# Two transformer layers on one core: Q made in halves in the transposes' PSUM bank, a third tile turned by VectorE, and one small factor moved to ScalarE

## The chip, the cores and the metric

The kernel runs on one core of one Trainium2 chip. The metric is the device time of one execution in microseconds (us); lower is better. A difference of some 2% is about what a measurement of this kernel can tell from none.

## The reference, cut to what matters

The input X is (2, 1024, 128). Two layers follow one another, each an attention and a feed-forward part with layer norms and residuals. Only the first attention is touched by the change; its time is about two thirds of the whole.

```python
Q = einsum('bse,hec->bhsc', X, Wq) + bq      # 16 heads, c = 128 = two halves of d = 64
K = einsum('bse,hec->bhsc', X, Wk) + bk
V = einsum('bse,hed->bhsd', X, Wv) + bv      # d = 64
Q1, Q2 = Q[..., :d], Q[..., d:]; K1, K2 = K[..., :d], K[..., d:]
A1 = einsum('bhqd,bhkd->bhqk', Q1, K1) / sqrt(d)
A2 = einsum('bhqd,bhkd->bhqk', Q2, K2) / sqrt(d)
P  = softmax(A1) - lam * softmax(A2)         # 1024 queries x 1024 keys
O  = einsum('bhqk,bhkd->bhqd', P, V)         # then @ Wo + bo, layer norm, residual
```

## The kernel before, in words

The first attention is a loop over n = 0 to 31, one pass for each of 16 heads and 2 batch rows (n = 2 x head + batch row). A pass goes over 8 query tiles s of 128 queries, and each tile has two **units**, p = 0 for A1 and p = 1 for A2: unit v = 2s + p, called u0 to u15 below. Each engine has a program written out by hand in its own order over (n, s); only semaphores join them. The text calls the eight steps of a pass slots 0 to 7.

The way of one unit: TensorE fills a pair of PSUM banks with 128 x 1024 scores (`scores`, L1573 and L1574, six f16 matmuls); VectorE takes the negated row maximum (`maximum`, L1152); ScalarE takes the exponential with that bias into the SBUF ring E1 or E2 and sums the rows (`exponent`, L847). When both units of a tile are done, VectorE's `weigh` makes the reciprocals of both sums (L1159) and from them rho = lam x sum1 / sum2 (L1161). It stands one slot later, behind the maximum of the next tile's first unit. GpSimd (`subtract`) then makes E2 x rho (L655) and E1 - E2 (L656). The 1 / sum1 is applied at the end of the pass: SyncE writes the reciprocals to DRAM and reads them back broadcast (`spread_r`, L458 and L462), and `normalise` (L1182, slot 7 of the next pass) multiplies the result by them.

The difference must be turned (keys onto partitions) before it is multiplied with V. For six tiles TensorE does it (`turn`, L1585) in two pieces of four 128 x 128 transposes through one PSUM bank, TRB, each piece copied out by ScalarE (`keep_t`, L858) before the next may come. A tile is turned three slots after its scores. For tiles 0 and 2 (`BY_DVE`) VectorE turns 32 x 32 blocks (`turn_blocks`, L1204, in slots 3 and 5, behind the maximum of the slot's second unit), and SyncE stores the blocks to DRAM and loads them back in place (`store_blocks` L471, `load_turned` L483). `values` (L1599) multiplies the turned tiles of the pass before with V, in pieces in slots 3 to 6; in slot 3 it stands between the slot's two units, so that u7 is filled behind it.

Work for the next pass lies between: K in two halves (`project_k` L1660, `high_k` L865, `low_k` L1166: a float16 high part by ScalarE, and the rest by VectorE), V (`project_v`, `keep_v` L1215), and Q. Q is made whole in slot 2 (`project_q` L1632, six matmuls), `high_q` (L871) on ScalarE and `low_q` (L1172) on VectorE take its parts out, and SyncE copies its halves to the other partitions (`swap_q`, L490 and L491), which u0 of the next pass waits for.

Six of eight PSUM banks are three pairs that the units take in turn (`ring`). The turn skips a place twice in a pass: before u1, where the output product of an earlier pass (`to_out` L1613, `add_out` L1194) takes a pair, and before u5, where Q takes one. So u1 waits for the exponential of u15 of the pass before, and u5 for that of u3; other units wait for the exponential of the unit three places earlier. u7 waits for `low_q`.

Of the kernel before, what the change touches and what calls it, by code (L numbers as in the profile page):

```python
# [7 lines left out]
ALU = mybir.AluOpType  # L8
# [20 lines left out]
def two_layers(nc, a, out):  # L29
    ctx = ExitStack()  # L30
    with ctx:
# [27 lines left out]
        wq_s = sb("wq_s", [128, 128])  # L59
        wk_s = sb("wk_s", [128, 128])  # L60
# [87 lines left out]
        wqh, wkh = [r16(15360 + 256 * i, 256).rearrange("p (l c) -> p l c", l=2) for i in range(2)]  # L148
# [191 lines left out]
        BY_DVE = (0, 2)  # L340
# [16 lines left out]
        Y_PAIR, Q_PAIR = 2, 0  # L357
# [25 lines left out]
        def _(sp):  # L383
# [69 lines left out]
            def spread_r(n, half):  # L453
# [4 lines left out]
                sp.dma_start(scr[half].rearrange("(p t) -> p t", t=4), rr[:, n % 2, 0, 4 * half:4 * half + 4]).then_inc(s_row_dma, 16)  # L458
# [6 lines left out]
            def store_blocks(n, i):  # L465

                sp.wait_ge(s_bt_ok, 2 * n + i + 1)
                if n >= 1:
                    sp.wait_ge(s_ptr_dma[(n - 1) % 2], 64 * ((n - 1) // 2 + 1))
                for j in range(4):  # L470
                    sp.dma_start(ptd[i].rearrange("(m p) (b c) -> p m b c", m=4, b=4)[:, :, j, :],  # L471
                                 stage[i][32 * j:32 * j + 32, :].rearrange("p (m c) -> p m c", m=4)).then_inc(s_ptw_dma, 16)

            def load_turned(n, i):

                sp.wait_ge(s_ptw_dma, 64 * (2 * n + i + 1))
# [5 lines left out]
                for k in range(2):  # L482
                    sp.dma_start(PT[2 * n % 3][k][:, at:at + 4, :, :], ptd[i].rearrange(  # L483
                        "p (b k c q) -> p b k c q", b=4, k=2, c=4)[:, :, k, :, :]).then_inc(s_ptr_dma[n % 2], 16)

            def swap_q(m):

                p = m % 2
                sp.wait_ge(s_qlo_ok, m + 1)
# [3 lines left out]
            for n in range(-1, last0 + 1):  # L493
# [23 lines left out]
                if n + 1 < last0:  # L517
                    swap_q(n + 1)
# [98 lines left out]
        def _(pool):  # L617
# [8 lines left out]
            def scale_q(h):  # L626
                pool.wait_ge(s_ld_wq, 16 * (h + 1))
                if h > 0:
                    pool.wait_ge(s_q_mm, 2 * h)
                P.tensor_scalar(wq_s[:, :], wq_raw[:, :], SCALE0, 1.0, ALU.mult, ALU.mult).then_inc(s_wqs_ok, 1)  # L630

            def part_w(h):
# [5 lines left out]
                P.tensor_copy(wqh[:, 0, :], wq_s[:, :])  # L638
                link(P.tensor_copy(wkh[:, 0, :], wk_s[:, :]))
                P.tensor_tensor(wqh[:, 1, :], wq_s[:, :], wqh[:, 0, :], ALU.subtract)  # L640
                P.tensor_tensor(wkh[:, 1, :], wk_s[:, :], wkh[:, 0, :], ALU.subtract).then_inc(s_wlo_ok, 1)
# [8 lines left out]
            def subtract(n, s):  # L650
# [4 lines left out]
                link(P.tensor_scalar(e2, e2, rho[:, s:s + 1], 1.0, ALU.mult, ALU.mult))  # L655
# [9 lines left out]
            def prepare(n, s):  # L665
# [39 lines left out]
                if (n, s) == (last0 - 1, 2):  # L705
                    pool.wait_ge(s_q_mm, last0)
# [12 lines left out]
            scale_q(0)  # L719
            for n in range(last0):  # L720
# [82 lines left out]
        def _(act):  # L803
# [33 lines left out]
            def exponent(n, s, p):  # L837
                u = 16 * n + 2 * s + p
                bank = ring(2 * s + p)
                act.wait_ge(s_max, u + 1)  # L840
                if p == 0:
                    prev, tile = (n, s - 4) if s >= 4 else (n - 1, s + 4)
                    if tile in BY_DVE:
                        act.wait_ge(s_bt_ok, 2 * prev + BY_DVE.index(tile) + 1)
# [5 lines left out]

            def keep_t(n, s, i):
# [3 lines left out]
                if s in (1, 4) and i == 0:  # L855
# [12 lines left out]
            def high_q(m):  # L868
                act.wait_ge(s_q_mm, m + 1)
                at_least(act, s_fill, 16 * (m - 1))  # L870
                A.activation(QT[m % 2][:, 0, :], PS[:, Q_PAIR:Q_PAIR + 2, :].rearrange("p a b -> p (a b)"),  # L871
                             ACT.Identity, bias=bqk[:, m // 2, 0:1]).then_inc(s_qhi_ok, 1)

            for n in range(-1, last0 + 1):
                prv, own, nxt = n >= 1, 0 <= n < last0, n + 1 < last0
                for s in range(8):
# [4 lines left out]
                    if s == 2 and n == -1:  # L881
                        act.wait_ge(s_bias_ev, 1)
                        high_q(0)
# [18 lines left out]
                    if s == 2 and nxt and own:  # L902
# [1219 lines left out]
```

## Time and profile before

| | |
|---|---|
| time before, median of 3 runs | 1576.91 us (1574.72 to 3416.54) |
| the profiled execution | 1573.77 us, its span 1572.0 us |
| TensorE busy | 1439.6 us (92%) |
| VectorE (DVE) busy | 1376.4 us (88%) |
| ScalarE (ACT) busy | 1198.3 us (76%) |
| GpSimd (POOL) busy | 1003.8 us (64%), nearly all of it in the first attention |
| ScalarE's Q part (L871) | 30 times between 74.9 and 1001.1 us, once in a pass |

Spans and starts are in us from the first instruction. A row of a timeline gives start, duration, engine, line, operation, output<-input, and in brackets how long the engine was idle before it and what ended that. An engine's next instruction often starts a little before the end of the last one, so the text takes the distance of two starts where it needs what an instruction occupies. TensorE's busy time is modelled.

### The profile page before, as it was taken

How to read it: one execution, taken by the hardware profiler on the slowest of the kernel's cores; microseconds unless marked ns; L12 is line 12 of the kernel's file. 1: busy time of each engine (PE TensorE's matmuls, PEld its weight loads, DVE VectorE, ACT ScalarE, POOL GpSimd, SP SyncE). 2: the span in 40 equal slices, each digit the busy share in tenths (PEclk: the TensorE clock that was granted, in tenths of full speed). 3: DMA queues.
4: the chain of work that ended last, by engine and by line, in shares of the span. 5: the costliest groups of instructions: out<-in, count | busy, mean ns of one | idle time of the engine just before them, and what ended most of it. 6: DMA issues, size and time to landing. Idle time of an engine off the chain costs nothing.

```text
span 1572.0 us, 28031 instructions
## 1 busy us (share of the span) xinstructions
PE 1439.6 (92%) x10243; PEld 588.5 (37%) x10243; DVE 1376.4 (88%) x2107; ACT 1198.3 (76%) x1911; POOL 1003.8 (64%) x727
## 2 busy tenths in 40 slices
PE   5899999999999999999999999986685999999985
PEld 1434443344434443344334433434541222222223
DVE  6798998999899989999999989988687999999947
ACT  4787888888888888888888888874342888888882
POOL 2999998898898988989889889880032011111112
PEclk9999999999999999999999999997696999999997
DMA  4243433343244323433343333420000110000001
GB/s 126 76 105 92 106 86 82 102 112 90 78 103 110 96 77 104 109 92 85 91 107 105 83 91 93 114 68 1 1 22 21 31 35 15 16 16 16 16 16 34
DMA packets 154641, 110.80 MB, mean 70 GB/s; under 512 B 31381, under 2 KB 142906, under 8 KB 154506
## 3 DMA queue, kind: packets, MB, share of 16 engines
q1 hardware_dynamic: 154378, 108.99, 26.5%
q8 instruction: 82, 1.34, 0.4%
q14 instruction: 53, 0.43, 0.1%
q0 software_dynamic: 128, 0.03, 0.0%
HBM read 53.82 MB, written 34.87 MB: 56 GB/s over the span
## 4 chain that ended last, share of the span: by engine, by line
PE 53%; ACT 14%; DVE 13%; issue 11%; POOL 7%; DMA 1%; SPq 0%; POOLq 0%; ACTq 0%; DVEq 0%
PE PS L1573 14%; PE PS L1585 10%; PE PS L1599 9%; ACT ering L847 7%; PE PS L1980 4%; POOL ering L656 3%; DVE nmx L1152 2%; PE PS L1942 2%; DVE region L1172 2%; PE PS L1632 2%; PE PS L1964 2%; ACT region L871 2%; DVE mxp L1479 2%; ACT ering L1059 2%; POOL ering L655 2%
## 5 line engine op out<-in xcount | busy, mean ns | idle before, releaser
L1152 DVE TENSOR_REDUCE nmx<-PS 128x1 f32<-128x1024 f32 x512 | 620.1, 1216 | 54.4 <-PE PS L1574 53.5
L847 ACT ACTIVATE ering<-PS,nmx 128x1024 f32<-128x1024 f32 x512 | 570.6, 1116 | 109.6 <-DVE nmx L1152 109.5
L656 POOL TENSOR_TENSOR ering<-ering 128x1024 f32<-128x1024 f32 x256 | 604.2, 2360 | 21.4
L1573 PE MATMUL PS<-region 64*128 64x512 f16 x1536 | 405.1, 381 | 20.4 <-ACT ering L847 14.5
L1574 PE MATMUL PS<-region 64*128 64x512 f16 x1536 | 405.2, 381 | 0.0
L655 POOL TENSOR_SCALAR ering<-ering,rho 128x1024 f32<-128x1024 f32 x256 | 287.3, 1122 | 95.2 <-DVE rho L1161 94.5
L1479 DVE TENSOR_REDUCE mxp<-PS 128x2 f32<-128x1024 f32 x256 | 304.2, 1222 | 34.3 <-PE PS L1964 29.9
L1059 ACT ACTIVATE ering<-PS 128x1024 f32<-128x1024 f32 x256 | 259.6, 1024 | 70.0 <-PE PS L1942 64.1
L1585 PE MATMUL PS<-ident,ering 128*128 128x128 f32 x1536 | 251.5, 286 | 15.6 <-ACT t L858 8.1
L1585 PEld LDWEIGHTS PS<-ident,ering 128*128 128x128 f32 x1536 | 161.6, 141 | 201.7 <-issue 73.8
L1573 PEld LDWEIGHTS PS<-region 64*128 64x128 f16 x1536 | 112.6, 94 | 261.3 <-ACT ering L847 110.2
L1980 PE MATMUL PS<-ering,acc 128*32 128x256 f32 x2048 | 160.5, 391 | 5.0 <-ACT ering L1059 1.5
L761 POOL TENSOR_TENSOR on<-osb,rcp 128x512 f32<-128x512 f32 x16 | 20.4, 1276 | 155.3 <-DMA rcp<-scr 155.3
L1574 PEld LDWEIGHTS PS<-region 64*128 64x128 f16 x1536 | 112.5, 94 | 0.0
L1599 PE MATMUL PS<-t,region 128*64 128x512 f32 x224 | 108.3, 608 | 0.0
L1599 PE MATMUL PS<-region 128*64 128x512 f32 x216 | 104.5, 609 | 0.0
L847 ACT ACTIVATION_READ_ACCUMULATOR ering<-PS,nmx 128x1 f32 x512 | 104.1, 203 | 0.0
L858 ACT ACTIVATE t<-PS 128x512 f32<-128x512 f32 x132 | 78.9, 598 | 28.0 <-PE PS L1585 27.2
L858 ACT ACTIVATE region<-PS 128x512 f32<-128x512 f32 x124 | 74.1, 598 | 20.5 <-PE PS L1585 19.7
L1204 DVE STREAM_TRANSPOSE t<-ering 128x1024 f32<-128x1024 f32 x64 | 79.0, 1234 | 0.0
L1161 DVE TENSOR_SCALAR rho<-sums,rr,cols 128x1 f32<-128x1 f32 x256 | 69.9, 273 | 9.3
L779 POOL TENSOR_TENSOR yT<-yT,yc 128x512 f32<-128x512 f32 x12 | 15.2, 1270 | 88.5 <-ACT yc L1040 88.5
(301 smaller groups left out, 1876.2 us busy)
## 6 DMA issues: line engine op xcount, KB each, us to landing
ptd<-t SPq DMA_DIRECT2D x256, 128.0 KB, 2.4
region<-region SPq DMA_DIRECT2D x64, 256.0 KB, 3.5
t<-ptd SPq DMA_DIRECT2D x44, 256.0 KB, 3.5
region<-ptd SPq DMA_DIRECT2D x44, 256.0 KB, 3.5
va<-ptd SPq DMA_DIRECT2D x20, 256.0 KB, 3.4
acc<-ptd SPq DMA_DIRECT2D x20, 256.0 KB, 3.5
osb<-scr SPq DMA_DIRECT2D x32, 128.0 KB, 3.3
rcp<-scr SPq DMA_DIRECT2D x32, 128.0 KB, 3.3
```

What stands on the lines that cost most here:

```text
L655: link(P.tensor_scalar(e2, e2, rho[:, s:s + 1], 1.0, ALU.mult, ALU.mult))
L656: P.tensor_tensor(e1, e1, e2, ALU.subtract).then_inc(s_sub_ok, 1)
L847: A.activation((E1, E2)[p][s % 4], PS[:, bank:bank + 2, :].rearrange("p a b -> p (a b)"), ACT.Exp, bias=nmx[:, 2 * s + p:2 * s + p + 1], s ...
L858: A.activation(PT[(2 * n + half) % 3][i][:, at:at + 4, :, :].rearrange("p b k q -> p k b q"), TRB.rearrange("p (k b q) -> p k b q", k=4, b ...
L1059: A.activation(ering[:, c % 8, :, :], PS[:, at:at + 2, :], ACT.Exp, scale=SCALE1).then_inc(s_exps1, 1)
L1152: V.tensor_reduce(nmx[:, 2 * s + p:2 * s + p + 1], PS[:, bank:bank + 2, :].rearrange("p a b -> p (a b)"), AX.X, ALU.max, negate=True).then ...
L1479: V.reduce_max(part[:, 2 * hp:2 * hp + 2, qt, kh:kh + 1], PS[:, at:at + 2, :], AX.X).then_inc(s_maxed1, 1)
L1573: MM(PS[:, bank, :], top[0:64, ql, q], KT[b][0:64, p, kl, :], start=(j == 0), stop=(j == 2))
L1574: mm = MM(PS[:, bank + 1, :], bottom[64:128, ql, q], KT[b][64:128, p, kl, :], start=(j == 0), stop=(j == 2))
L1585: mm = TR(TRB[:, j * 128:j * 128 + 128], E1[s % 4][:, k * 128:k * 128 + 128], ident[:, :])
L1599: mm = MM(MISC[64 * half:64 * half + 64, :], vt, PT[(2 * n + half) % 3][j // 4][:, :, j % 4, :], start=(j == 0), stop=(j == 7))
L1980: mm = MM(OT[32 * i:32 * i + 32, at], vst[:, n % 2, k, i, :], ering[:, c % 8, i // 2, at], start=(k == 0 and half == 0), stop=(k == 7 and ...
```

## The change

Four things are changed in the first attention.

- Q of the next pass no longer takes a place in the ring of pairs. It is made in two halves of 512 tokens in the bank TRB, in slots 3 and 4. `high_q` stands behind the slot's second exponential in slots 3 and 4, `low_q` behind the first maximum in slots 4 and 5, and `swap_q` behind the store of the second turned tile. The ring skips only the place of the output product.
- VectorE turns three tiles (0, 1 and 2, in slots 3, 4 and 5), TensorE five. With tiles 0 to 2 off TensorE, TRB has no transposes in slots 3 to 5.
- For tiles 2, 3, 4, 6 and 7 rho is made without lam by ScalarE (`ratio`, a 128 x 1 activation behind the next tile's first exponential), and lam is the second factor in GpSimd's product.
- The reciprocals are written to DRAM with the tile index outermost, in runs of one number, so that `normalise` reads them in order; and the four instructions that split Wq and Wk on GpSimd become two over both.

```diff
-        BY_DVE = (0, 2)
+        BY_DVE = (0, 1, 2)
+        BY_ACT = (2, 3, 4, 6, 7)
...
-        def ring(v):
-            at = v + (1 if v >= 1 else 0) + (1 if v >= 5 else 0)
-            return 2 * (at % 3)
+        def turn_of(n, v):
+            return 17 * n + v + (1 if v >= 1 else 0)
+        def ring(n, v):
+            return 2 * (turn_of(n, v) % 3)
...
+        def q_done(m, i):
+            return 2 * m + i if m else 1
+        def q_place(m, i):
+            if m == 0:
+                return PS[:, 0:2, :].rearrange("p a b -> p (a b)"), slice(0, T)
+            return TRB, slice(HF * i, HF * i + HF)
... SyncE
-                sp.dma_start(scr[half].rearrange("(p t) -> p t", t=4), rr[:, n % 2, 0, 4 * half:4 * half + 4]).then_inc(s_row_dma, 16)
+                sp.dma_start(scr[half].rearrange("(t p) -> p t", t=4), rr[:, n % 2, 0, 4 * half:4 * half + 4],
+                             allow_slow_non_contiguous=True).then_inc(s_row_dma, 16)
...
-                if n + 1 < last0:
-                    swap_q(n + 1)
...
                     spread_r(n, 0)
                     load_turned(n, 0)
                     store_blocks(n, 1)
+                    if n + 1 < last0:
+                        swap_q(n + 1)
                     load_turned(n, 1)
+                    store_blocks(n, 2)
+                    load_turned(n, 2)
... GpSimd, subtract
-                link(P.tensor_scalar(e2, e2, rho[:, s:s + 1], 1.0, ALU.mult, ALU.mult))
+                link(P.tensor_scalar(e2, e2, rho[:, s:s + 1], cols[:, LAM:LAM + 1] if s in BY_ACT else 1.0, ALU.mult,
+                                     ALU.mult))
... ScalarE
+            def ratio(n, s):
+                act.wait_ge(s_rr_ok, 8 * n + s + 1)
+                if s > 0 or n > 0:
+                    act.wait_ge(s_rho_ok, 8 * n + s)
+                A.activation(rho[:, s:s + 1], sums[:, s, 0:1], ACT.Identity, scale=rr[:, n % 2, 1, s:s + 1],
+                             bias=0.0).then_inc(s_rho_ok, 1)
...
+                    if (own if s else prv) and (s + 7) % 8 in BY_ACT:
+                        ratio(n if s else n - 1, (s + 7) % 8)
...
-                    if s == 2 and nxt and own:
-                        high_q(n + 1)
                     if own:
                         exponent(n, s, 1)
+                    if s in (3, 4) and nxt and own:
+                        high_q(n + 1, (3, 4).index(s))
... VectorE
                 V.reciprocal(rr[:, b, :, s], sums[:, s, :]).then_inc(s_rr_ok, 1)
+                if s in BY_ACT:
+                    return
...
-                V.tensor_tensor(on[:, :].rearrange("p (t q) -> p t q", t=4), MISC.rearrange("p (t q) -> p t q", t=4),
-                                RB[n % 2][:, :].rearrange("p (q t) -> p t q", t=4), ALU.mult).then_inc(s_on_ok, 1)
+                V.tensor_tensor(on[:, :], MISC, RB[n % 2][:, :], ALU.mult).then_inc(s_on_ok, 1)
...
                         maximum(n, s, 0)
+                    if s in (4, 5) and nxt and own:
+                        low_q(n + 1, (4, 5).index(s))
...
-                    if s == 2 and nxt and own:
-                        low_q(n + 1)
-                    if own and s in (3, 5):
-                        turn_blocks(n, s // 2 - 1)
+                    if own and s - 3 in BY_DVE:
+                        turn_blocks(n, BY_DVE.index(s - 3))
... TensorE
-                elif v == 7 and n + 1 < last0:
-                    pe.wait_ge(s_qlo_ok, n + 2)
-                elif v in (1, 2, 5, 6):
+                elif v in (1, 2):
                     at_least(pe, s_exp, u - 1)
...
+                if (s, i) == (BY_PE[0], 0) and n + 1 < last0:
+                    pe.wait_ge(s_qlo_ok, 2 * (n + 1) + 1)
... project_q(m, i)
+                    at_least(pe, s_tr_ev, turned(m - 1, 0))
+                    if i == 1:
+                        pe.wait_ge(s_qlo_ok, q_done(m, 0))
...
-            PIECES = {3: (0, 1, 2), 4: (3,), 5: (4, 5, 6), 6: (7,)}
+            PIECES = {3: (0, 1, 2), 4: (3, 4), 5: (5, 6), 6: (7,)}
...
-                    if s == 2 and nxt and own:
-                        project_q(n + 1)
+                    if s == 3 and nxt and own:
+                        project_q(n + 1, 0)
                     if prv and s in PIECES:
...
                             values(n - 1, j)
+                    if s == 4 and nxt and own:
+                        project_q(n + 1, 1)
```

## Rows read from the trace of the kernel before

**Rows 1.** Stretches of one pass: length, busy us by engine, clock, DMA share, GB/s.
```profile
546.73:560.22 13.49, 13.25 (x90) 5.36 (x92) 11.82 (x16) 11.54 (x21) 10.28 (x6) 1.00 0.08 22
560.22:574.51 14.29, 13.85 (x94) 5.62 (x91) 13.90 (x21) 11.48 (x21) 13.42 (x13) 1.00 0.61 152
574.51:578.49 3.98, 3.98 (x30) 1.98 (x29) 3.38 (x6) 3.67 (x8) 3.90 (x3) 1.00 0.46 136
sum 31.76, PE 31.08 PEld 12.96 DVE 29.11 ACT 26.69 POOL 27.60; mean PE 10.36 PEld 4.32 DVE 9.70 ACT 8.90 POOL 9.20
```

**Rows 2.** `high_q` from 60 to 1040 us: durations, first and last start.
```profile
L871 ACT ACTIVATE region<-PS,small x30: 1108/1108/1110, 74.9 to 1001.1; 128x1024 f16<-128x1024 f32 x30
```

**Rows 3.** VectorE's timeline in this pass: u1, `low_q`, u7, a turned tile, u15.
```profile
546.73 1.22 DVE L1152 TENSOR_REDUCE nmx<-PS 128x1 f32<-128x1024 f32 x1 [0.57 <-PE PS L1574]
...
557.51 1.28 DVE L1172 SCALAR_TENSOR_TENSOR region<-PS,small,region 128x1024 f16<-128x1024 f32 x1 [0.99 <-ACT region L871]
...
560.22 1.21 DVE L1152 TENSOR_REDUCE nmx<-PS 128x1 f32<-128x1024 f32 x1
561.35 1.23 DVE L1204 STREAM_TRANSPOSE t<-ering 128x1024 f32<-128x1024 f32 x1
...
574.51 1.21 DVE L1152 TENSOR_REDUCE nmx<-PS 128x1 f32<-128x1024 f32 x1
```

**Rows 4.** Chain of waits in this pass: start, us, what (a piece of `turn`, `project_q`, `values`).
```profile
552.61 0.59 PE PS L1585 x4
553.20 1.29 PE PS L1632 x6
...
565.81 2.73 PE PS L1599 x12
```

**Rows 5.** ScalarE's timeline in this pass: exponential of u3, copy of tile 7, exponential of u4.
```profile
552.42 1.11 ACT L847 ACTIVATE ering<-PS,nmx 128x1024 f32<-128x1024 f32 x1 [0.48 <-DVE nmx L1152]
...
554.10 0.60 ACT L858 ACTIVATE va<-PS 128x512 f32<-128x512 f32 x1
554.58 1.12 ACT L847 ACTIVATE ering<-PS,nmx 128x1024 f32<-128x1024 f32 x1
```

**Rows 6.** TensorE's timeline: the first matmul of u1 in this pass.
```profile
545.86 0.39 PE L1573 MATMUL PS<-region 64*128 64x512 f16 x1
```

**Rows 7.** Groups of instructions: VectorE from 60 to 1040 us, then ScalarE, whole run.
```profile
L1161 DVE TENSOR_SCALAR rho<-sums,rr,cols 128x1 f32<-128x1 f32 x246 | 67.2, 273 | 9.0
L1166 DVE SCALAR_TENSOR_TENSOR region<-PS,small,region 128x512 f16<-128x512 f32 x60 | 44.8, 747 | 0.0
...
L1182 DVE TENSOR_TENSOR on<-PS,osb 128x512 f32<-128x512 f32 x15 | 16.4, 1093 | 0.0
L1215 DVE TENSOR_TENSOR region<-PS,bv_b 128x512 f32<-128x512 f32 x20 | 13.6, 680 | 0.0
...
L1009 ACT ACTIVATE gt<-cols 128x1 f32<-128x1 f32 x1 | 0.2, 203 | 0.0
```

**Rows 8.** SyncE's queue in this pass: start and us of each issue.
```profile
562.61 1.77 SPq L471 DMA_DIRECT2D ptd<-t  x4
564.48 0.40 SPq L458 DMA_DIRECT2D scr<-rr  x1
566.48 0.47 SPq L462 DMA_DIRECT2D osb<-scr  x1
567.04 1.24 SPq L483 DMA_DIRECT2D region<-ptd  x2
```

**Rows 9.** DMA issues of the page: count, KB each, median us to landing.
```profile
region<-region SPq DMA_DIRECT2D x64, 256.0 KB, 3.5
t<-ptd SPq DMA_DIRECT2D x44, 256.0 KB, 3.5
```

**Rows 10.** GpSimd's two costliest groups, whole run.
```profile
L656 POOL TENSOR_TENSOR ering<-ering 128x1024 f32<-128x1024 f32 x256 | 604.2, 2360 | 21.4
L655 POOL TENSOR_SCALAR ering<-ering,rho 128x1024 f32<-128x1024 f32 x256 | 287.3, 1122 | 95.2 <-DVE rho L1161 94.5
```

More of the change, by code:

```diff
@@ L58, in two_layers @@
         on = sb("on", [128, HF])
[L59 to L60 removed]
+        wqk_s = sb("wqk_s", [128, 2, 128])
+        wq_s, wk_s = wqk_s[:, 0, :], wqk_s[:, 1, :]
         wv_s = sb("wv_s", [128, 2, D0])
@@ L147, in two_layers @@
         iota = xs[:, :, :].rearrange("p l t -> p (l t)").bitcast(F32)
-        wqh, wkh = [r16(15360 + 256 * i, 256).rearrange("p (l c) -> p l c", l=2) for i in range(2)]
+        wqkh = r16(15360, 512).rearrange("p (i l c) -> p i l c", i=2, l=2)
+        wqh, wkh = wqkh[:, 0, :, :], wqkh[:, 1, :, :]
         G2 = eflat[:, 4096:8192].rearrange("p (k n) -> p k n", n=N)
@@ L516, in _ @@
                     load_weights()
-                if n + 1 < last0:
-                    swap_q(n + 1)
+                if n == -1:
+                    swap_q(0)
                 if n == -1:
@@ L719, in _ @@
             scale_q(0)
+            pool.wait_ge(s_ld_l0, 48)
             for n in range(last0):
@@ L843, in exponent @@
                     if tile in BY_DVE:
-                        act.wait_ge(s_bt_ok, 2 * prev + BY_DVE.index(tile) + 1)
+                        at_least(act, s_bt_ok, len(BY_DVE) * prev + BY_DVE.index(tile) + 1 if prev >= 0 else 0)
                     else:
@@ L854, in keep_t @@
                 act.wait_ge(s_tr_mm, turned(n, s) + i + 1)
-                if s in (1, 4) and i == 0:
+                if s in (3, 4) and i == 0:
                     at_least(act, s_pv_mm, n - 1 + half)
@@ L882, in _ @@
                         act.wait_ge(s_bias_ev, 1)
-                        high_q(0)
+                        high_q(0, 0)
                         high_k(0, 0)
@@ L1168, in low_k, with low_q @@
                                        in1=KT[m % 2][:, part, 0, :], op0=ALU.add, op1=ALU.subtract).then_inc(s_klo_ok, 1)
[L1170 to L1174 removed]
+            def low_q(m, i):
+                src, at = q_place(m, i)
+                dve.wait_ge(s_qhi_ok, q_done(m, i))
+                V.scalar_tensor_tensor(out=QT[m % 2][:, 1, at], in0=src, scalar=bqk[:, m // 2, 0:1],
+                                       in1=QT[m % 2][:, 0, at], op0=ALU.add, op1=ALU.subtract).then_inc(s_qlo_ok, 1)
             def normalise(n):
@@ L1241, in _ @@
                         dve.wait_ge(s_bias_ev, 1)
-                        low_q(0)
+                        low_q(0, 0)
                         low_k(0, 0)
@@ L1593, in values @@
                 if j == 0:
-                    pe.wait_ge(s_ptr_dma[n % 2], 64 * (n // 2 + 1))
+                    c = len(BY_DVE) * n + len(BY_DVE) - 1
+                    for i in range(2):
+                        pe.wait_ge(s_ptr_dma[i], 32 * ((c - i) // 2 + 1))
                 if j % 4 == 0:
@@ L1612, in to_out, with project_q @@
                     r = slice(64 * half, 64 * half + 64)
-                    mm = MM(PS[:, Y_PAIR + half, :], wo_s[r, :], on[r, :], start=True, stop=True)
+                    mm = MM(PS[:, y_pair(n) + half, :], wo_s[r, :], on[r, :], start=True, stop=True)
                 mm.then_inc(s_y_mm, 1)
-            def project_q(m):
+            def project_q(m, i):
                 if m < 2:
@@ L1622, in project_q @@
                     pe.wait_ge(s_xlo_ok, 4)
+                if m == 1:
+                    pe.wait_ge(s_xt_ev, 4)
                 if m >= 1:
-                    pe.wait_ge(s_exp, 16 * (m - 1) + 3)
-                for i in range(2):
-                    at = slice(m % 2 * T + i * HF, m % 2 * T + i * HF + HF)
-                    dst = PS[:, Q_PAIR + i, :]
+                    at_least(pe, s_tr_ev, turned(m - 1, 0))
+                    if i == 1:
+                        pe.wait_ge(s_qlo_ok, q_done(m, 0))
+                for k in range(2) if m == 0 else (i,):
+                    at = slice(m % 2 * T + k * HF, m % 2 * T + k * HF + HF)
+                    dst = PS[:, k, :] if m == 0 else TRB
                     if m < 2:
@@ L1702, in _ @@
                     if s == 0 and n == -1:
-                        project_q(0)
+                        project_q(0, 0)
                         project_k(0, 0)
```

65 lines of the change are left out of this document (31 added, 34 removed).

## The prediction

> **What bounds the kernel now.** By busy time TensorE leads, and in the pass looked at closely it is busy 31.08 of 31.76 us [rows 1]; `high_q`, once a pass, comes 29 intervals apart between 74.9 and 1001.1, so a pass takes 31.9 us on average [rows 2]. The change takes work off TensorE, which invites the reading that the pass gets shorter by it. A busy share over the pass hides that its three stretches have different limits, so I read VectorE's timeline next [rows 3] and cut the pass at the maxima that stand where the limit changes [rows 1]:
>
> - A, from u1's maximum to u7's, 13.49 us: VectorE is busy 11.82 of it; the reader should see it waiting for TensorE before u1 (0.57) and for ScalarE's Q part before `low_q` (0.99) [rows 3].
> - B, from u7's maximum to u15's, 14.29 us: VectorE is busy 13.90. Here VectorE runs almost without a gap, so it is the limit, though TensorE with 13.85 looks equally full.
> - C, from u15's maximum to the next u1's, 3.98 us: u1 may only be filled when the exponential of u15 is done, since the output product takes a pair ahead of u1. So in every pass the engines meet here; a lead that one has gained is lost.
>
> The pass is the sum of A, B and C. The change keeps the wait at u1, so I price each stretch along the work that ends last in it.
>
> **Stretch A.** The work that fixes u7 after the change: u1's maximum, the output sum, u2's, K's first rest, the factors of tile 0, u3's, then the exponential of u3, which starts 5.69 after u1's maximum (546.73 to 552.42 [rows 3, 5]). None of this is edited. 1.68 later comes the first copy of tile 7, 0.48 after that the exponential of u4 [rows 5]. An exponential holds ScalarE about 1.1 [rows 5], so the second copy of tile 7 starts at 5.69 + 1.68 + 0.48 + 1.1 = 8.95. Now Q's first half follows: it needs TRB, so it waits for that copy, 0.60 [rows 5] and some 0.06 of signalling: 9.61. Half of `project_q` is 0.65 and 0.1 for the switch (1.29 for both halves [rows 4]): 10.36. Then the three pieces of `values` in slot 3, 2.73 [rows 4]: 13.09. u7 is filled, and its maximum follows the first matmul of a unit by 0.87 (545.86 to 546.73 [rows 3, 6]): 13.96. So A becomes 13.96, 0.47 longer. Before, all of Q stood in slot 2 where TensorE waited for tile 7's copies anyway; that cover is lost for half of it, and the other half isn't needed. VectorE loses the 0.99 wait and `low_q`'s 1.28 from A, yet that buys nothing: it stands idle instead until u7 is filled, some 2.9 us by this working.
>
> **Stretch B.** VectorE's list between u7 and u15 changes by:
> - a third block transpose, 1.23 less 0.07 of overlap with what follows: +1.16 [rows 3];
> - `low_q` twice at half width, as the rest of K of the same shape, 0.747 less 0.07 [rows 7]: +1.36. In whole it was 1.28 in stretch A [rows 3];
> - rho of tiles 3, 4 and 6 left out, 0.273 less 0.08 each [rows 7]: -0.58 (tiles 2 and 7 lie in A and C, where VectorE has slack);
> - `normalise` reading in order: its bounds are 1.093 as now and 0.680, the nearest product of that shape from PSUM with contiguous operands [rows 7]. I take 0.70, as its reads become like that row's: -0.39, or 0 at the other end;
> - the gaps of B, 14.29 - 13.90 = 0.39 [rows 1]; three quarters of it should go, since units come earlier relative to VectorE: -0.3, or 0.
> Sum: +1.25, between +1.15 and +1.95. Can the other engines feed that list? Each half of `high_q` starts behind an exponential; VectorE reaches `low_q` about 0.3 after it is ready. Q's second half must wait for `low_q`'s first, which leaves TensorE idle for about 1.2; the next units are still filled 0.7 before VectorE wants them. Tiles 1 and 2 are subtracted by GpSimd 3 us or more before their block transposes.
>
> **Stretch C.** No row changes on its path: u15's maximum, the exponential of u15 and u1's fill. `ratio` for tile 6 now comes ahead of u15's exponential; a ScalarE instruction of one column lasts 0.203 [rows 7], which is the upper end. ScalarE may wait there for u14's maximum anyway, and TensorE reaches u1 a little earlier: -0.15 is the lower end. I take 0, between them.
>
> **Edits that I cost at nothing.** Two pieces of `turn` a pass, 0.59 each [rows 4], leave TensorE in slot 4, inside B, where VectorE sets the pace; were VectorE not there, they would be worth 1.2. ScalarE loses two copies of 0.60 [rows 5] and gets five `ratio` of 0.2 and a split `high_q`: even. GpSimd starts five products about 1.3 later, behind an exponential; it works 2.360 + 1.122 a tile [rows 10], 27.9 a pass, against over 33 now, and idles before tiles 0 and 2 today, which takes up the delay. The merged splitting of Wq and Wk saves it a little.
>
> SyncE is moved most. `swap_q` must land before u0 of the next pass, and now stands behind a store, `spread_r`, a load and another store. From u7's maximum: the first block transpose ends and its store starts 562.61 - 560.22 = 2.4 later [rows 3, 8]; the store, 1.8; the reciprocals' write waits for tile 3's, 4.4; the broadcast read comes 2.0 behind it, 6.4; the load ends at 8.2, the second store at 10.3 [rows 8]; the second copy of `swap_q` starts at 10.9 and lands 3.5 later [rows 9]: 14.4. u0 is due at about 16.0, so 1.6 is left. The reciprocals' write is the unknown: 512 runs of one number now, 128 runs of four before. The near row is 2.0 [rows 8]; the upper end is a load of 512 runs of 512 bytes, 3.5 [rows 9], which would leave 0.1. At both ends u0 isn't held; beyond the upper one it would be, which is the fourth rival. The Trainium skill, "DMA: Bandwidth & Descriptors", section Specifications, speaks against this edit: a transfer under 512 bytes is done by read-modify-write. By that rule the write would lie at the slow end or beyond it, and the sum would grow by what it lies beyond; no run here shows runs of 4 bytes written to DRAM, and the runs of 16 bytes, as far below 512, took the 2.0.
>
> **Sum.** 0.47 + 1.25 + 0 = 1.72 a pass. The first passes are built otherwise (Q and K from single float32 matmuls, loads still under way), so I count the 28 from n = 3 on: 48 us, and 1573.8 + 48 = 1622 us, from the profiled execution's 1573.77. The median of the runs is 3 us above that execution; I leave that in the range.
>
> **Rivals.**
> - *TensorE is the limit* (faster). For it: 31.08 of 31.76 busy [rows 1]. Then a pass loses 2 x 0.59 [rows 4], and 28 passes give 33: 1541. It decides if u7 starts without the waits for tile 7's copies and VectorE isn't full in B. Against: 13.90 of 14.29 in B [rows 1], to which 1.25 is added. Chance 0.07.
> - *Stretch A shortens* (no change). If the waits for the copies of tile 7 in A fell away, TensorE's own work would be left: 13.25 busy [rows 1] less half of Q, 0.65, is 12.6. A would be 0.9 shorter than now, against B's 1.25: +0.35 x 28, 1584. Against: the copies' place on ScalarE behind the exponentials isn't edited. With B at its ends and partial gains this covers 1570 to 1608. Chance 0.20.
> - *GpSimd becomes the limit*: its product with two pointers instead of one and a constant might last up to the two-tensor 2.360 [rows 10]. Five a pass at +1.24 make its pass 27.9 + 6.2 = 34.1 and more with the weights: +3 a pass, 1658. Nothing in the rows speaks for a second pointer costing so much. Chance 0.03.
> - *SyncE's queue holds u0*: were the write of single numbers to take 5.5, `swap_q` would land 3.5 - 1.6 = 1.9 late and C grow by nearly that: 28 x 1.8 above the forecast, 1672. Chance 0.03.
> - *`ratio` isn't off the path*, so one part of the change doesn't do what it says: if GpSimd's later start held the turns of slots 0 to 2, A would grow by up to 1 more: 1650. Chance 0.03.
>
> **Numbers.** The forecast has 0.64, with 1605 to 1638 from the bounds of A, B and C. About 2% is what a measurement of this kernel tells from no change, here 1545 to 1608. The forecast but for 0.03 of it and the last three rivals lie above that: slower 0.70. Within it are the second rival and those 0.03: 0.23. Faster 0.07. For 8 in 10 the range goes from 1578, a little under the second rival's own figure, to 1640; outside are TensorE's rival, the lower part of the second and most of the last three, 0.19 in all.
>
> **What would show it.** After: VectorE idle 2 to 3 us before u7's maximum, and almost never between u7 and u15; B near 15.5, A near 14, the pass near 33.4; TensorE with a gap of about 1 us before Q's second half; `normalise` near 0.7. Wrong would be: a pass under 31.5, u7's maximum under 13 behind u1's, or GpSimd's L655 above 1.2.

## The result, and the profile after

The changed kernel takes 1864.03 us (median of four runs; 1860.77 to 1866.31), the kernel before 1576.91 beside it (median of three; 1574.72 to 1577.81): 1.182 times as long, 95% interval 1.179 to 1.185. A fourth run of the kernel before took 3416.54 us, more than twice the others, and is not counted. The forecast was 1622, slower but far too little: stretch A came out as priced, B 0.6 us under it, and the miss lies in C.

Stretches A, B and C of one pass, cut at the same maxima as in [rows 1] (length, busy us by engine, granted clock, DMA share, GB/s); then, at the end of that pass, the 7 us in which u0 is waited for and the 6 us after them:

```profile
609.97:623.99 14.02, 12.88 (x85) 5.16 (x87) 10.43 (x14) 11.23 (x23) 12.20 (x8) 0.99 0.25 62
623.99:638.92 14.93, 13.46 (x90) 5.20 (x87) 14.89 (x19) 11.23 (x21) 10.97 (x9) 1.00 0.17 37
638.92:651.71 12.79, 6.17 (x29) 2.75 (x28) 3.10 (x6) 4.11 (x9) 6.28 (x4) 0.73 0.81 221
sum 41.74, PE 32.51 PEld 13.12 DVE 28.42 ACT 26.57 POOL 29.45; mean PE 10.84 PEld 4.37 DVE 9.47 ACT 8.86 POOL 9.82
...
639.00:646.00 7.00, 0.75 (x7) 0.51 (x5) 1.72 (x3) 2.94 (x7) 6.20 (x4) 0.89 0.98 260
646.00:652.00 6.00, 5.63 (x24) 2.46 (x24) 1.59 (x3) 1.38 (x2) 0.00 (x0) 0.57 0.59 178
```

A is 14.02 (13.49 before, forecast 13.96) and B 14.93 (14.29, forecast 15.54). C is 12.79 (3.98, forecast unchanged). The other passes but the last two, which have less to do, are like this one: the distance between two `add_out` lies at 40.6 to 42.7, against 31.77 before.

The chain of waits of that pass says what fills C (start, us, what ended last):

```profile
625.13 1.24 DVE t L1238
626.40 0.33 SPq L488
...
628.26 8.07 DMA scr<-rr
636.35 0.49 SPq L478
...
636.92 0.56 SPq L501
...
638.25 0.57 SPq L488
...
640.91 5.22 DMA region<-region
646.12 0.25 issue
```

Read it from the top: the first block transpose ends, SyncE stores it, issues the reciprocals' write and waits 8.07 us for its landing. Only then come the broadcast read, the load, the second store and `swap_q`, whose second copy lands 5.22 us later and releases u0. VectorE's timeline shows where it stands (in brackets idle before, and what ended that): ahead of u7 as forecast, ahead of u0 and u1 not. Last comes TensorE's row of u0:

```profile
623.99 1.23 DVE L1184 TENSOR_REDUCE nmx<-PS 128x1 f32<-128x1024 f32 x1 [3.18 <-PE PS L1606]
...
637.12 0.68 DVE L1216 TENSOR_TENSOR on<-PS,rcp 128x512 f32<-128x512 f32 x1
...
647.87 1.23 DVE L1184 TENSOR_REDUCE nmx<-PS 128x1 f32<-128x1024 f32 x1 [7.15 <-PE PS L1606]
...
651.71 1.23 DVE L1184 TENSOR_REDUCE nmx<-PS 128x1 f32<-128x1024 f32 x1 [2.54 <-PE PS L1606]
...
646.37 0.58 PE L1605 MATMUL PS<-region 64*128 64x512 f16 x1 [6.62 <-DMA region<-region]
```

It is so in the whole run. TensorE's waits for `swap_q` there (us in total, times, longest), and the write's own line, all 64 of them (it took 2.0 in [rows 8]):

```profile
PE PS L1605 <- DMA region<-region: 201.6, 32, 7.3
...
L473 SPq DMA_DIRECT2D scr<-rr x64: 377/405/621, 47.1 to 1354.5; - x64
DMA to landing us min/median/max: 7.3/8.1/10.9
```

### The profile page after: what moved, and what is told of

It reads as the page before. It is cut to its first block, busy times and chain, and to the rows that moved or that the text cites. A ratio compares the mean times of both kernels' runs of the same rounds, so it can differ in the third digit from the quotient of the medians.

```text
span 1864.5 us, 28030 instructions
## 1 busy us (share of the span) xinstructions
PE 1464.6 (79%) x9987; PEld 583.7 (31%) x9987; DVE 1355.7 (73%) x2010; ACT 1200.5 (64%) x2038; POOL 1011.7 (54%) x697
## 3 DMA queue, kind: packets, MB, share of 16 engines
q1 hardware_dynamic: 231178, 142.56, 29.9%
## 4 chain that ended last, share of the span: by engine, by line
PE 27%; DMA 24%; DVE 15%; issue 13%; SPq 11%; ACT 9%; POOL 1%; ACTq 0%; POOLq 0%; DVEq 0%
DMA scr<-rr 14%; DMA region<-region 8%; SPq L488 6%; PE PS L1605 5%; PE PS L1635 5%; DVE nmx L1184 4%; ACT ering L869 4%; PE PS L2022 4%; SPq L501 3%; PE PS L1649 3%; DVE t L1238 2%; PE PS L1984 2%; DVE yT L1227 2%; PE PS L2006 2%; DVE mxp L1513 2%
## 5 line engine op out<-in xcount | busy, mean ns | idle before, releaser
L1605 PE MATMUL PS<-region 64*128 64x512 f16 x1536 | 422.9, 398 | 218.4 <-DMA region<-region 201.6
L1606 PE MATMUL PS<-region 64*128 64x512 f16 x1536 | 423.7, 398 | 0.0
L675 POOL TENSOR_SCALAR ering<-ering,rho,cols 128x1024 f32<-128x1024 f32 x160 | 191.4, 1196 | 345.1 <-ACT rho L878 344.9
L1605 PEld LDWEIGHTS PS<-region 64*128 64x128 f16 x1536 | 117.0, 96 | 460.1 <-issue 297.2
L1619 PE MATMUL PS<-ident,ering 128*128 128x128 f32 x1280 | 218.4, 295 | 39.4 <-ACT t L888 13.8
L1619 PEld LDWEIGHTS PS<-ident,ering 128*128 128x128 f32 x1280 | 141.4, 146 | 212.6 <-issue 97.5
L675 POOL TENSOR_SCALAR ering<-ering,rho 128x1024 f32<-128x1024 f32 x96 | 107.2, 1117 | 35.0 <-DVE rho L1195 34.7
L888 ACT ACTIVATE t<-PS 128x512 f32<-128x512 f32 x110 | 66.0, 600 | 92.2 <-PE PS L1619 92.0
L1238 DVE STREAM_TRANSPOSE t<-ering 128x1024 f32<-128x1024 f32 x96 | 118.6, 1235 | 2.7 <-DMA ptd<-t 2.7
L1606 PEld LDWEIGHTS PS<-region 64*128 64x128 f16 x1536 | 116.8, 96 | 0.0
L888 ACT ACTIVATE region<-PS 128x512 f32<-128x512 f32 x102 | 61.1, 599 | 82.9 <-PE PS L1619 82.9
L888 ACT ACTIVATE va<-PS 128x512 f32<-128x512 f32 x54 | 32.4, 599 | 88.5 <-PE PS L1619 88.5
```

Source lines behind the costliest of these rows:

```text
L675: link(P.tensor_scalar(e2, e2, rho[:, s:s + 1], cols[:, LAM:LAM + 1] if s in BY_ACT else 1.0, ALU.mult, ALU.mult))
L888: A.activation(PT[(2 * n + half) % 3][i][:, at:at + 4, :, :].rearrange("p b k q -> p k b q"), TRB.rearrange("p (k b q) -> p k b q", k=4, b ...
L1605: MM(PS[:, bank, :], top[0:64, ql, q], KT[b][0:64, p, kl, :], start=(j == 0), stop=(j == 2))
L1606: mm = MM(PS[:, bank + 1, :], bottom[64:128, ql, q], KT[b][64:128, p, kl, :], start=(j == 0), stop=(j == 2))
L1619: mm = TR(TRB[:, j * 128:j * 128 + 128], E1[s % 4][:, k * 128:k * 128 + 128], ident[:, :])
```

## The experiments

Passes are given as the distance between two `add_out`, ratios against the kernel before run beside it (medians 1573.8 to 1574.7 us), with a 95% interval.

**The write in fours again.** Does the single number alone explain C?

```diff
-  sp.dma_start(scr[half].rearrange("(t p) -> p t", t=4), ...)   # 512 runs of one number
+  sp.dma_start(scr[half].rearrange("(p t) -> p t", t=4), ...)   # 128 runs of four, as before
   normalise: the strided reading of before
```

> The changed kernel with one part undone: the reciprocals are written to DRAM in runs of four numbers again, and normalise reads them with a stride again. Theory: the write of single numbers lands 8.1 us after its issue (2.0 before), SyncE waits for that before the second store and the copy of Q's halves, and u0 of the next pass waits for that copy; stretch C is 12.8 long instead of 4. Then C goes back to about 3.9, A stays 14.0, B becomes 14.9 + 0.4 = 15.3, the pass 33.2 against 31.8, and the time 1574 + 28 x 1.45 = about 1615 us. Rival 1 (TensorE is the limit once the queue is free): about 1541. Rival 2 (Q in halves through the transposes' bank, or the third turned tile, is what holds the pass): it stays near 1860.

Measured 1629.7 us (1628.6 to 1633.6), ratio 1.035 [1.033, 1.037]. The write lands in 2.8 (median), and the stretches of one pass are:

```profile
609.94:623.97 14.03, 12.75 (x85) 4.95 (x87) 10.38 (x15) 11.73 (x23) 13.76 (x8) 1.00 0.18 52
623.97:639.31 15.34, 13.88 (x92) 5.49 (x89) 15.30 (x19) 11.34 (x21) 11.97 (x7) 1.00 0.57 155
639.31:643.25 3.94, 3.84 (x27) 1.59 (x25) 3.11 (x6) 3.76 (x8) 3.26 (x3) 1.00 0.80 237
sum 33.31, PE 30.47 PEld 12.04 DVE 28.79 ACT 26.83 POOL 28.99; mean PE 10.16 PEld 4.01 DVE 9.60 ACT 8.94 POOL 9.66
```

C is back at 3.94. So the write's form is 234 of the 287 us that were lost (1864.0 - 1629.7 of 1864.0 - 1576.9), though `normalise`, strided again, costs 0.41 a pass here. What is left, 33.31 a pass, is 0.56 under what the forecast's terms give with `normalise` as before (33.48 + 0.39 = 33.87). The time is some 15 us above the 1615 expected. About a third of the passes are 0.3 to 1.1 longer: u0 still waits for `swap_q` 13 times, 16.0 us in all. The slack on SyncE is thinner than the working's 1.6, for the write lands in 2.8 here and `swap_q` in 3.9, where it had 2.0 and 3.5.

**Pairs.** Does the landing go by the number of runs, or does any short run cost 8 us?

```diff
-  sp.dma_start(scr[half].rearrange("(t p) -> p t", t=4), ...)
+  sp.dma_start(scr[half].rearrange("(a p t) -> p a t", a=2, t=2), ...)   # 256 runs of 8 bytes
   normalise reads in pairs
```

> The changed kernel with the reciprocals written in pairs: 256 runs of 8 bytes a half, between the 512 runs of 4 bytes of the change and the 128 runs of 16 bytes of the kernel before; normalise reads its operands in pairs. My theory (the write's landing goes by the number of its runs, 8.1 us for 512 and 2.0 to 2.8 for 128): it lands in 4.0 to 4.6, u0 is about 2 us late instead of 6.4, stretch C is 5 to 7 us, and the time 1640 to 1720. Rival (any run under 16 bytes costs the same 8 us, whatever the number): 1820 to 1870. Second rival (8 bytes go like 16): landing under 3.2, 1615 to 1635.

Measured 1666.8 us (1663.3 to 1668.8), ratio 1.058 [1.057, 1.060].

```profile
L473 SPq DMA_DIRECT2D scr<-rr x64: 377/402/628, 48.0 to 1149.5; - x64
DMA to landing us min/median/max: 3.1/3.9/5.9
```

The time lies in the range of the first theory, the landing just under its 4.0. Medians of 2.8, 3.9 and 8.1 us for 128, 256 and 512 runs of the same 2 KB: the landing grows as the runs get more and shorter, and the time with the landing.

**SyncE doesn't stand and wait.** With the single numbers kept, SyncE goes on to the load, the store and `swap_q`, and reads the reciprocals back later.

```diff
   spread_r(n, half): write only
+  read_r(n, half): wait for the landing, then the broadcast read
   store 0, spread_r(n, 0), load 0, store 1, swap_q, load 1, store 2, load 2,
+  read_r(n, 0)          # read_r(n - 1, 1) stands ahead of store 0
```

> The changed kernel with the write of single numbers kept, but SyncE no longer waits for it in place: it issues the write where it stood, and waits for its landing and issues the broadcast read later (first half behind the third tile's load, second half ahead of the next pass's first store). Theory, only SyncE's wait costs: A 14.0, B 14.9, C 3.9, pass 32.8, time about 1605 us, some 10 below the version with runs of four, since normalise keeps its 0.68 us. Rival (the 512 small writes hold the DMA engines themselves, and the transfers behind them land late all the same): the copy of Q's halves lands several us later and the time stays over 1700 us.

Measured 1811.2 us, ratio 1.150 [1.147, 1.152]: the rival. SyncE's queue, and the page's row of `swap_q` (median us to landing; 3.5 in [rows 9], 4.7 in the changed kernel):

```profile
606.31 0.42 SPq L473 DMA_DIRECT2D scr<-rr  x1
...
611.91 0.52 SPq L511 DMA_DIRECT2D region<-region  x1
612.47 0.74 SPq L512 DMA_DIRECT2D region<-region  x1
```
```profile
region<-region SPq DMA_DIRECT2D x64, 256.0 KB, 9.4
```

`swap_q` is now issued 5.6 us behind the write instead of 12.1, but lands in 9.4 instead of 4.7, and u0 waits 145.1 us in 30 passes all the same. It isn't `swap_q` alone: in this pass the load issued 2.2 us behind the write and the second store issued behind that land just as late (medians of the whole run 3.8 and 3.0):

```profile
L504 SPq DMA_DIRECT2D acc<-ptd x1: 625/625/625, 609.1 to 609.1; - x1
DMA to landing us min/median/max: 9.4/9.5/9.7
...
L491 SPq DMA_DIRECT2D ptd<-t x4: 424/456/568, 609.8 to 611.4; - x4
DMA to landing us min/median/max: 8.6/8.7/9.0
```

So the wait on SyncE is only one way in which the write does harm: transfers issued behind it on the queue land late as well. How the transfers share the queue isn't shown.

**The write at the end of the queue.** With the single numbers kept, `spread_r(n, 0)` stands behind the last load.

```diff
   store_blocks(n, 0)
-  spread_r(n, 0)
   load_turned(n, 0), store 1, swap_q, load 1, store 2, load 2
+  spread_r(n, 0)
```

> The changed kernel with one move in SyncE's queue: the write and the broadcast read of the first half's reciprocals (spread_r of half 0) stand behind the last load of the turned blocks instead of ahead of the first; the single numbers stay. My theory (the write does harm only because swap_q and what swap_q waits for are in flight or in the queue beside it): u0 is no longer held, stretch C returns to about 4.0 us, the pass to 32.9 to 33.3 (A 14.0, B 14.5 to 14.9 with the faster normalise), and the time to 1612 to 1635. Rival (the write of numbers delays whatever is in flight, wherever it stands; now it is the store and load of tile 2 and the second half's write right behind): the pass stays over 36, the time over 1700.

Measured 1787.1 us, ratio 1.135 [1.133, 1.137]: the rival. The chain followed back from SyncE's last instruction before 650 us:

```profile
606.03 9.68 DMA scr<-rr
...
616.62 7.92 DMA scr<-rr
...
626.42 0.53 SPq L488
```

Both halves' writes now stand one behind the other at the start of a pass, 17.6 us, and the first store begins at 626.4. u0's wait is short now (0.78 in this pass), but the lateness comes out elsewhere: `values` wait 1.21 for a load, and the third block transpose waits for the store of its staging buffer, 77.8 us in 28 passes. In this window the chain stays with SyncE's transfers, and over half of it is the two writes. So moving the write behind the last load only moves the lateness; no other place was tried.

**The numbers' write in the kernel before.** That part of the change alone; `swap_q` stands ahead of the stores there.

```diff
   (the kernel before)
+  the write of single numbers, and normalise in order
```

> The kernel before with one part of the change alone: the reciprocals written as single numbers, and normalise reading in order. There swap_q stands ahead of the stores, about 5 us before the write. My theory: the write lands about 8 us behind its issue here too, but nobody that is due soon waits for it; normalise falls from 1.09 to 0.68 in stretch B, where VectorE is full, so the pass becomes up to 0.4 shorter: 1562 to 1576. Rival (512 runs of one number cost the pass their landing time wherever they stand): over 1620.

Measured 1604.8 us (1603.5 to 1611.7), ratio 1.020 [1.018, 1.023]. Neither figure was hit. Most passes are 31.76, as before: `normalise` lasts 0.68, but what VectorE saves it partly waits for TensorE behind it (0.25), so the -0.39 of that term gains nothing there. Six passes of 29 take 34.7 to 38.4. In one of those (SyncE's queue, then TensorE):

```profile
293.54 2.06 SPq L472 DMA_DIRECT2D ptd<-t  x4
300.81 1.20 SPq L484 DMA_DIRECT2D region<-ptd  x2
302.06 0.62 SPq L499 DMA_DIRECT2D wq_raw<-in_L_attn_Wq  x1
302.77 0.38 SPq L458 DMA_DIRECT2D scr<-rr  x1
```
```profile
305.45 0.61 PE L1599 MATMUL PS<-region 128*64 128x512 f32 x1 [2.56 <-DMA region<-ptd]
```

The second store of the pass of [rows 8], in the kernel before:

```profile
569.34 2.11 SPq L471 DMA_DIRECT2D ptd<-t  x4
```

With the write in single numbers SyncE has fallen behind: the second store goes out just after u1's maximum (292.95), where before it stood some 9 us ahead of it (569.34, and 578.49 in [rows 1]), and `values` wait 2.56 for the load. So the write isn't free in the kernel before either; it only has more slack there.

**Only the ratio.** The kernel before with rho of tiles 2, 3, 4, 6 and 7 made by `ratio`.

```diff
   (the kernel before)
+  BY_ACT = (2, 3, 4, 6, 7), ratio on ScalarE, lam as the second factor in GpSimd's product
```

> The kernel before with one part of the change alone: rho of tiles 2, 3, 4, 6 and 7 made by ScalarE, lam multiplied in by GpSimd. Q, the turned tiles and the write of the reciprocals are as before. Theory, VectorE is the limit of stretch B: each reciprocal with rho holds VectorE 0.39, a reciprocal alone 0.07 (changed kernel's timeline), so B loses 3 x 0.32 = 0.96 and the pass 0.5 to 0.96, as far as TensorE, 13.85 busy of 14.29 there, lets it: 1547 to 1560 us. Rival (TensorE is the limit of the pass): within 5 us of 1574. Rival (GpSimd's later start holds the turns): slower than 1580.

Measured 1591.3 us, ratio 1.010 [1.008, 1.012]: clear of the interval, though under the 2% that a measurement tells apart, and in the range of the last rival. Passes alternate between 31.81 and 32.55, the longer ones where GpSimd splits the weights. At the end of one of those TensorE waits for GpSimd's difference, as it does 20 times in the run, 16.3 us in all; below it, GpSimd's timeline in the next pass (no bracket: no idle time):

```profile
588.28 0.65 PE L1600 MATMUL PS<-ident,ering 128*128 128x128 f32 x4 [0.72 <-POOL ering L658]
...
600.18 2.35 POOL L658 TENSOR_TENSOR ering<-ering 128x1024 f32<-128x1024 f32 x1
604.57 1.20 POOL L656 TENSOR_SCALAR ering<-ering,rho,cols 128x1024 f32<-128x1024 f32 x1 [2.04 <-ACT rho L859]
```

GpSimd has worked without a stop from 572.00 on and then stands 2.04 us for a rho that ScalarE makes behind its exponential: the later start isn't taken up by its idle time as I had it.

That explains the longer passes. The shorter ones wait for no difference and still gain nothing. Stretches B and C of a usual pass of the run with the numbers' write, then of a shorter pass of this one:

```profile
574.18:588.40 14.22, 13.78 (x93) 5.55 (x90) 13.59 (x20) 11.40 (x21) 13.35 (x13) 1.00 0.42 88
588.40:592.45 4.05, 4.05 (x31) 2.05 (x30) 3.45 (x6) 3.74 (x8) 3.97 (x3) 1.00 0.68 74
...
603.23:617.21 13.98, 13.48 (x91) 5.33 (x88) 13.16 (x16) 11.83 (x24) 12.27 (x8) 1.00 0.56 157
617.21:621.54 4.33, 4.33 (x33) 2.31 (x32) 3.20 (x6) 4.20 (x9) 4.15 (x3) 1.00 0.46 136
```

VectorE had 0.4 and some 0.9 less to do in B, but B lost only 0.07 and 0.31, and C took it back: B and C are 18.27 and 18.31 together, 18.27 before [rows 1]. In all three TensorE waits 0.4 to 0.5 ahead of u8 and then shows no gap up to the next u1. So in the kernel before VectorE isn't what sets B and C together. That TensorE's own work sets them fits, but no run isolates it. The other reading cost the prediction's sum nothing, since the change fills VectorE up in B.

**u7 first.** The version with fours, with u7 filled ahead of slot 3's Q half and values. It tests stretch A's working.

```diff
-  if own and s >= 4: scores(n, s, 1)     # ahead of turn, Q and values
+  if own and s >= 3: scores(n, s, 1)
```

> The version with runs of four, and besides on TensorE in slot 3 the scores of u7 stand ahead of Q's first half and of the three pieces of values instead of behind them. Theory: in stretch A VectorE idles some 3 us before u7's maximum only because values stand between u6 and u7; with u7 filled at once A shrinks from 14.0 to about 11.1, and a part comes back as a gap of about 1.2 before u8's maximum, so the pass loses about 1.7 of 33.2: 31.5, about 1567 us. Rival (A is held by the copies of tile 7 and not by values): within 5 us of the version with runs of four.

Measured 1573.0 us (1569.0 to 1575.4), ratio 0.999 [0.997, 1.000]; pass 31.4 as the theory had it, and the time is that of the kernel before. A is 10.80, so the 3.38 of Q's half and three values (0.65 and 2.73 by [rows 4]) were what held u7. Part of it comes back in B, where VectorE now waits 1.20 ahead of u8.

**The values two to a slot**, on top of that.

```diff
-  PIECES = {3: (0, 1, 2), 4: (3, 4), 5: (5, 6), 6: (7,)}
+  PIECES = {3: (0, 1), 4: (2, 3), 5: (4, 5), 6: (6, 7)}
```

> The version with fours and with u7 filled ahead of Q's half and the values, with the values spread two to a slot over slots 3 to 6 instead of three, two, two, one. VectorE stands 1.2 us idle ahead of u8 there. My theory: TensorE has no gap from u5's filling to u15's (12.00 busy of 12.00 in that stretch), so the order in it is worth nothing: 1566 to 1578, pass 31.3 to 31.6. Rival (VectorE's gap ahead of u8 is on the path): the pass loses 0.9, 28 of them 25 us: 1545 to 1552.

Measured 1551.3 us (1550.0 to 1553.0), ratio 0.985 [0.984, 0.987]: the time of the rival, though a pass loses 0.57 and not its 0.9. It is the fastest version, 1.5% under the kernel before: clear of the interval, but less than the 2%. B of the version before it, B of this one, and the sum of its pass:

```profile
621.95:638.59 16.64, 16.64 (x105) 6.35 (x105) 15.40 (x21) 12.68 (x24) 14.20 (x11) 1.00 0.51 147
...
611.25:627.06 15.81, 15.81 (x99) 5.81 (x99) 15.39 (x21) 12.39 (x24) 14.24 (x11) 1.00 0.59 156
...
sum 30.83, PE 29.74 PEld 12.10 DVE 28.87 ACT 26.81 POOL 28.84; mean PE 9.91 PEld 4.03 DVE 9.62 ACT 8.94 POOL 9.61
```

B was 16.64 with TensorE busy 16.64 of it, which I had read as TensorE being the limit. Six of its matmuls now fall into C (105 and 99 in the rows), so B and C are taken together: the trace has 129 matmuls there in both versions, in 20.60 us with TensorE busy 20.50 before, and in 20.07 with 20.07 now. The same matmuls in another order take less time: a TensorE shown busy all through, its ends modelled, is not proof of a limit.

**The ratio back on VectorE**, in the version with u7 first.

```diff
-  BY_ACT = (2, 3, 4, 6, 7)
+  BY_ACT = ()
```

> The version with fours and with u7 filled ahead of Q's half and the values, with all eight ratios made by VectorE again (rho of tiles 2, 3, 4, 6, 7 back on VectorE, none on ScalarE, GpSimd's product with one pointer). My theory: TensorE sets slots 3 to 7, and in slots 0 to 2 it waits for tile 7's and 6's copies behind ScalarE's exponentials; three ratios of 0.28 that ScalarE no longer makes there let those copies come earlier, 0.2 to 0.4 a pass: 1562 to 1568. Rival (VectorE is the limit in slots 3 to 7 and the ratio's move was worth its forecast 0.58 a pass): 1583 to 1592. No difference (1570 to 1576) would say that the step is off the path in both directions.

Measured 1584.4 us (1580.9 to 1585.2), ratio 1.006 [1.004, 1.008]: the rival. The pass is 32.00, so the ratio is worth 0.61 in a usual pass there (the time is 11 us longer and not 17, as six passes of the version with u7 first are 0.5 to 0.8 longer than its others). The forecast had 0.58 for tiles 3, 4 and 6 in B; that the two agree is partly luck, since 0.26 of the 0.61 lies in A (11.06 against 10.80).

**Other tiles for the ratio**, in the fastest version.

```diff
-  BY_ACT = (2, 3, 4, 6, 7)
+  BY_ACT = (3, 4, 5, 6)
```

> The fastest version so far (fours, u7 ahead, values spread) with ScalarE's ratios for tiles 3, 4, 5 and 6 instead of 2, 3, 4, 6 and 7. The row of that version shows VectorE without a gap from u8 to u15 and with gaps of 0.3 to 0.7 in slots 0 to 2. My theory: tile 5's rho off VectorE's full stretch takes 0.19 a pass, tiles 2 and 7 back on VectorE cost nothing and give ScalarE 0.2 to 0.4 in slots 0 to 2, where TensorE waits 0.38 and 0.71 for its copies: 1538 to 1548. Rival (GpSimd, idle 1.2 us a pass there, becomes the limit or slots 0 to 2 don't shorten): 1549 to 1556.

Measured 1553.7 us (1549.4 to 1554.6), ratio 0.986 [0.984, 0.988]; pass 30.83 as without it: the rival. No gain: neither VectorE's 0.3 less in B nor ScalarE's two fewer ratios outside it shorten the pass, and TensorE's waits for copies in slots 0 to 2 stay at 0.99 us (0.20 + 0.79, against 0.38 + 0.71 = 1.09).

**The order alone in the kernel before.** u7 first and the values two to a slot, without the change.

```diff
   (the kernel before)
+  if own and s >= 3: scores(n, s, 1), and PIECES as in the fastest version
```

> The kernel before with nothing but the order of TensorE's work edited: u7 filled ahead of slot 3's values, and the values two to a slot. It tells how much of the faster version's gain needs the change at all. My theory: there TensorE is busy 31.08 of 31.76 us a pass and VectorE has no room between u7 and u15, so the order can give at most the 0.7 us that TensorE idles, 28 passes 19 us: 1556 to 1574. Rival (the order alone is what made the faster version): 1545 to 1555, as fast as that. Second rival (u7 ahead waits for VectorE's rest of Q, and TensorE idles for it): over 1580.

Measured 1643.8 us, ratio 1.044 [1.043, 1.046]: the second rival. TensorE's row of u7:

```profile
631.04 0.39 PE L1573 MATMUL PS<-region 64*128 64x512 f16 x1 [2.19 <-DVE region L1172]
```

There u7 takes the place in the ring that whole Q stood in, and waits for `low_q`. So with Q in the ring this order costs time; the gain of the fastest version came with Q in the transposes' bank.

## Why the prediction was wrong

**Stretch A: right.** 14.02 against 13.96, VectorE 3.18 idle ahead of u7 against some 2.9. That the Q half and the values hold u7 is shown by putting them behind it (14.03 to 10.80).

**Stretch B: right in its terms, 0.6 too high in their sum.** It is 14.93 against 15.54; in fours, with `normalise` strided, 15.34 against 15.93 without that term. The 0.41 between the two versions is `normalise`'s term (-0.39 forecast). The third transpose holds VectorE 1.16 as forecast, the half of `low_q` 0.65 (0.68). Mis-sized were the rhos left out: where none follows, the reciprocal holds VectorE 0.07 and not 0.19, so that a tile saves 0.31 instead of 0.19, three tiles 0.36 more; and the gaps of B shrank to 0.04, by 0.35 instead of 0.3. With `low_q` and `normalise` these make up some 0.5 of the 0.6; the rest is open. That the limit of B was VectorE's in the kernel before too isn't borne out (see *Only the ratio*); in the changed kernel it is, since B shortens by the whole of `normalise`'s 0.41. Queueing was as said: TensorE stands 1.17 ahead of Q's second half, and VectorE has no gap from u7 to u15.

**The edits costed at nothing: here it failed**, in the one sentence on SyncE's unknown. The write was priced at 2.0, with an upper end of 3.5 from a load of 512 runs of 512 bytes, and "at both ends u0 isn't held". It takes 8.07 in the pass shown. The rest of that working held: by it `swap_q`'s second copy is issued 10.9 behind u7's maximum, and with 8.07 for 2.0 that becomes 17.0; measured, 640.91 - 623.99 = 16.9. It then lands in 5.22, not 3.5, while the DMA engines are at a share of 0.98. So u0 starts 22.4 behind u7's maximum (646.37 - 623.99) where it was due at 16.0: 6.4 late, and TensorE is idle for 6.62 ahead of it. u0's first matmul in the kernel before and in fours:

```profile
575.38 0.39 PE L1573 MATMUL PS<-region 64*128 64x512 f16 x1
...
639.79 0.39 PE L1605 MATMUL PS<-region 64*128 64x512 f16 x1
```

Of C's 8.8, 6.6 lie ahead of that matmul: it starts 7.45 behind u15's maximum (646.37 - 638.92), before 0.87 (575.38 - 574.51). The other 2.2 come behind the gap, up to u1's maximum: 5.34 (651.71 - 646.37) against 3.11 before, and against 3.46 in fours (643.25 - 639.79), which has the same order of work. So 1.9 of it goes with the clock: in C the granted clock is 1.00 in fours, and here it is 0.57 in the 6 us from 646 on, near the lower of TensorE's two levels (1.2 of 2.4 GHz), after the 6.62 without work; u0's first matmul takes 0.58 there against 0.39.

In 28 passes C costs (12.79 - 3.98) x 28 = 247 us. With B's 0.6 less, the pass is 8.26 longer than forecast (41.74 - 33.48), 231 in 28, of a miss of 242.

The upper end was no bound. It came from a transfer with as many runs, but of 512 bytes and in the other direction; no row of before had many short runs to DRAM. The row that I took for the nearest, 128 runs of 16 bytes, differs in what the landing was then seen to go by, the number and length of the runs. The fourth rival was the right mechanism with too small a price (5.5) and a chance of 0.03; with both ends of an unknown taken from unlike rows, it should have had several times that, and the range should have reached its figure. Nor do the 1605 to 1638 follow from the working: it gives no bounds for A, and those of B and C alone make 1615 to 1647. The other upper end that came from an unlike row was none either: `ratio`, put at 0.203 at most, takes 0.283.

The rule that spoke against the edit pointed the right way: the Trainium skill, "DMA: Bandwidth & Descriptors", section Specifications, puts line rate at 512 bytes and more. But it doesn't explain the size, since 16, 8 and 4 bytes, all far below, land in 2.8, 3.9 and 8.1 us. Nearer to the runs is the Trainium skill, "DMA: Bandwidth & Descriptors", section Rules for kernel authors, by which a last dimension that isn't contiguous is cut into one descriptor per element: the trace agrees, for the page of the profile counts 231178 packets on SyncE's queue after and 206602 in fours, 24576 more, which is 64 writes x 384 runs (after, then in fours):

```profile
q1 hardware_dynamic: 231178, 142.56, 29.9%
...
q1 hardware_dynamic: 206602, 142.56, 31.7%
```

**The other rivals.** *Stretch A shortens* and *TensorE is the limit* did not occur in the changed kernel; once u7 came first A did shorten. The pass of 30.83 comes near the 30.6 of the second, but nothing shows that TensorE is what sets it. *GpSimd becomes the limit* was wrong in its reason: the product with two pointers takes 1.196 (1.117 with one). *`ratio` isn't off the path* was wrong for the changed kernel but right for the kernel before, where TensorE waits for GpSimd (16.3 us in all; +0.4 a pass on average).

**What stays open.** What a run costs where is not known: whether the 8.1 us come from the number of packets alone, from their length or from numbers that share a line in DRAM wasn't tried, nor whether the write would hold the others up if another engine issued it. Nor is it shown what sets the 30.83 of the fastest version.

## What to carry to other kernels

A DMA's layout is part of its price: before an edit turns rows into single elements to spare another engine some 0.4 us, count the runs, and if no row of the trace has as many of that length and direction, say that there is no upper bound and give the "lands too late" case a real chance. Ask for each transfer on a queue that one engine issues in order who stands behind it and how much slack that one has (here 1.6 us by the working); here the transfers issued behind the many small packets landed late too, so issuing past them or moving them didn't help. And a part that is dead weight in one kernel can pay in another: the ratio cost 0.4 us a pass in the kernel before and saved 0.6 in the changed one with fours and u7 first.

## What the runs showed of the hardware that was not expected

- 2 KB written from SBUF to DRAM lands in 1.9 to 2.8 us as 128 runs, 3.9 as 256, 8.1 as 512 (medians): from 256 to 512 more than in proportion.
- Transfers issued on the same queue behind the 512 runs land late: a `swap_q` 5.6 us behind them in 9.4 us instead of 3.9 (in fours) or 4.7, a load 2.2 us behind them in 9.5, a store in 8.7.
- After 6.6 us without work TensorE came back at a granted clock of 0.57 for the next 6 us; from u0's first matmul to u1's maximum it took 1.9 us longer than at 1.00.
- ScalarE's 128 x 1 activation with a scale read from SBUF takes 0.283 us (median), against 0.203 for the one in [rows 7].
